# A new order of work and 163 matmuls without use in TensorE's planned pauses, in an eight-core graph and attention kernel

### What is the reference?

```python
def gnn(node_features, edge_features, adj, weight, bias):
    neighbor_node_features = adj @ node_features
    neighbor_edge_features = jnp.einsum('ij,ji->i', adj, edge_features)[:, None]
    support = jnp.concatenate((node_features, neighbor_node_features, neighbor_edge_features), axis=1)
    return support @ weight + bias

def ffn(x, ...):                      # nh = ne = 4, d = 32
    sx = jnp.einsum('bsh,ndh->bnsd', x, hl_w) + hl_b[None, :, None, :]
    q = jnp.einsum('bnsd,neod->bneso', sx, wq)
    k = jnp.einsum('bnsd,nod->bnso', sx, wk)
    v = jnp.einsum('bnsd,nod->bnso', sx, wv)
    scores = jnp.einsum('bnesd,bntd->bnest', q, k) * d ** 0.5 + causal
    qkv = jnp.einsum('bnest,bntd->bnesd', jax.nn.softmax(scores, axis=-1), v)
    out = jnp.transpose(qkv, (0, 1, 3, 2, 4)).reshape(b, nh, s, ne * d)
    gs = jax.nn.softmax(jnp.einsum('bnsf,nef->bnse', out, gate_w) + gate_b[None, :, None, :], axis=-1)
    mixed = jnp.einsum('bnsed,bnse->bnsd', out.reshape(b, nh, s, ne, d), gs)
    hn = layernorm(mixed + resid, ln_g, ln_b)
    ...
    hx = jax.nn.relu(fx @ fc1_w.T + fc1_b)
    hx = layernorm(hx @ fc2_w.T + fc2_b + fx, fnorm_g, fnorm_b)
    fg = jax.nn.softmax(fout @ fgate_w.T, axis=-1)
    return (fout.reshape(b, s, nh, d) * fg[..., None]).reshape(b, s, h)

x = x + gnn(_layernorm(x), adj, adj, weight, bias)     # x (2048, 128), adj (2048, 2048)
x = x + ffn(_layernorm(x)[None], ...)[0]
```

### What was edited?

Four things change. The ranks that decide ties have other values, and the rank of the chain of groups goes from 0.7 to 0.9. A task on VectorE is planned 0.1 us after an input from another engine, and each closing task of the first half 0.5 us later after such an input. Wherever the plan has TensorE waiting for 0.4 us or longer, the pause is filled with matmuls of 0.215 us planned length, 163 in all: an identity in bf16 times 512 columns of zeros, written to a PSUM bank that is free by the plan, or, if none is, added to a bank in which an accumulation is open. A small tile of zeros is set at the start for them.

```diff
--- before.py
+++ after.py
@@ -81,12 +81,17 @@
 
 
 RANKS = {
-    "chunk": (3.3, 1), "cmax": (1.4, 0), "scores": (5.8, 1), "exp": (-0.7, 2), "pv": (5.1, 2), "add_pair": (4.4, 0),
-    "sums": (2.6, 2), "turn_max": (5.2, 1), "max_rows": (1.6, 2), "row_max": (-0.5, 0), "edge": (-0.9, 1), "acc":
-    (4.9, 2), "turn": (-0.2, 0.5), "base": (-0.8, 1), "values": (2.3, 0), "logits": (4.8, 0.5),
+    "chunk": (3.7, 0.5), "cmax": (1.8, 0), "scores": (5.2, 1), "exp": (0.6, 2), "pv": (4.9, 2), "add_pair": (3.3, 2),
+    "sums": (-0.4, 0), "turn_max": (4.4, 1), "max_rows": (1.9, 0), "row_max": (0.2, 0), "edge": (-1.1, 0), "acc":
+    (4.9, 1), "turn": (8.0, 0.5), "base": (3.9, 0), "values": (2.2, 2), "logits": (0.3, 1),
 }
 CHAIN = ("x1", "rstd", "refine", "xn2", "xn2_b", "norm", "xn2T", "features", "sxT", "keys", "queries", "hi_k", "lo_k",
          "hi_q", "lo_q", "edge_sum", "nbr", "group", "cols", "v")
+
+
+FINISH = ("mix_turn", "gate_shift", "gate_exp", "shared", "centred1", "square1", "var1", "rstd1", "normed1", "fx_turn",
+          "fxT", "nonzero", "fc1", "hidden", "hidden_m", "fc2", "fc_out", "back", "centred2", "square2", "var2", "rstd2",
+          "normed2", "out_turn", "foutT", "fout", "out_logits", "out_shift", "out_exp", "result")
 
 
 def query_group(name):
@@ -102,7 +107,7 @@
 
 def rank_of(name, rank):
     if name[0] in CHAIN:
-        return 0.7
+        return 0.9
     first, more = RANKS.get(name[0], (rank, 0.0))
     return first + more * query_group(name)
 
@@ -263,12 +268,26 @@
 
 
 HOP = 0.1
+
+LEAD = {"PE": 0.0, "ACT": 0, "DVE": 0.1, "POOL": 0.0, "SP": 0.0}
+
+LAST_LEAD = 0.5
+
+FILL_US, FILL_FROM, FILL_PART = 0.215, 0.4, 1.0
 SLACK = {"PE": 0, "ACT": 0, "DVE": 0, "POOL": 0.0, "SP": 0.0}
 
 
 ANY = ("S0", "S1", "C", "A0", "A1")
 
 OPENED = {"S0": None, "S1": None, "C": None, "A0": ("nbr", 2), "A1": ("nbr", 3)}
+
+
+def fill_target(busy, opened, end, at, open_groups):
+
+    for bank in ANY:
+        if not busy[bank] and end.get(opened[bank], 0.0) <= at:
+            return bank, opened[bank]
+    return (open_groups[-1], None) if open_groups else (None, None)
 
 
 def schedule(todo):
@@ -280,7 +299,8 @@
     opened = dict.fromkeys(("M0", "M1", "O", *ANY))
     busy = {bank: bool(first) for bank, first in OPENED.items()}
     turns, unmet, then, ready = {}, {}, {}, {}
-    for name, (on, _, after, claim, _, _, _) in todo.items():
+    fills, open_groups = 0, []
+    for name, (on, _, after, claim, _, _, _) in list(todo.items()):
         if claim and claim != "ANY":
             turns.setdefault(claim, []).append(name)
         unmet[name] = len(after)
@@ -306,6 +326,27 @@
         (_, _, start), name, bank = best
         del ready[name]
         on, us, _, claim, free, lag, _ = todo[name]
+        if on == "PE":
+            pause = FILL_PART * (start - clock["PE"]) if start - clock["PE"] >= FILL_FROM else 0.0
+            while pause >= FILL_US:
+                target, before = fill_target(busy, opened, end, clock["PE"], open_groups)
+                if target is None:
+                    break
+                fill = ("fill", fills, target in open_groups)
+                todo[fill] = ("PE", FILL_US, [], None, None, 0.0, 0)
+                order["PE"].append(fill)
+                bank_of[fill], given[fill] = target, before
+                clock["PE"] += FILL_US
+                end[fill] = clock["PE"]
+                pause -= FILL_US
+                fills += 1
+            kind = name[0]
+            if kind == "acc" and name[2] in (0, BLOCKS - 1):
+                (open_groups.append if name[2] == 0 else open_groups.remove)(f"A{name[1] % 2}")
+            if kind == "pv" and TILES[name[1]][1] == 0:
+                open_groups.append("O")
+            if kind == "sums" and TILES[2 * name[1]][1] == GT * TILES[2 * name[1]][0] + GT - 2:
+                open_groups.remove("O")
         order[on].append(name)
         clock[on] = start + us
         end[name] = clock[on] + HOP + lag
@@ -324,8 +365,10 @@
         for other in then.get(name, ()):
             unmet[other] -= 1
             if not unmet[other]:
-                both = todo[other][0] == "SP"
-                ready[other] = max(end[a] - (todo[a][5] if both and todo[a][0] == "SP" else 0.0) for a in todo[other][2])
+                to = todo[other][0]
+                late = LEAD[to] + (LAST_LEAD if len(other) > 1 and other[0] in FINISH and other[1] < HALVES - 1 else 0.0)
+                ready[other] = max(end[a] - (todo[a][5] if to == todo[a][0] == "SP" else 0.0) + (late if todo[a][0] != to else 0.0)
+                                   for a in todo[other][2])
     if len(end) < len(todo):
         raise ValueError("some tasks can never start")
     return order, end, bank_of, {name: before for name, before in given.items() if before}
@@ -358,7 +401,7 @@
         w = {name: pack[:, s0:s0 + n] for name, (s0, n) in PACK.items()}
         ident, ident_bf = sb("ident", [P, P]), sb("ident_bf", [P, P], BF16)
         masks, masks_bf = sb("masks", [P, OT + QK]), sb("masks_bf", [P, OT + QK], BF16)
-        ones, eps = sb("ones", [P, P]), sb("eps", [P, 2])
+        ones, eps, zero_bf = sb("ones", [P, P]), sb("eps", [P, 2]), sb("zero_bf", [P, 2], BF16)
         blocks = sb("blocks", [P, BLOCK_RING, BLOCK_TILES, GW])
         strips = sb("strips", [P, STRIP_RING, GW])
         x1 = sb("x1", [P, NT, H])
@@ -462,7 +505,7 @@
                     sp.dma_start(pack[:, PACK_FIRST:PACK_W], a["weights"][:, PACK_FIRST:PACK_W]).then_inc(rest_w_in, 16)
                     sp.dma_start(masks[:], a["token_masks"]).then_inc(masks_in, 16)
                 elif kind == "key_ones":
-                    sp.wait_ge(const_steps, 5)
+                    sp.wait_ge(const_steps, 6)
                     sp.dma_start(keys[KR:KR + 4, :, :].bitcast(F32).rearrange("r h (b c) -> r (h b) c", c=P),
                                  ones[KR:KR + 4, :].unsqueeze(1).to_broadcast([4, NH * NT, P])).then_inc(key_ones_in, 16)
                 elif kind == "block":
@@ -505,7 +548,8 @@
             pool.memset(eps[:, 0:1], GNN_EPS).then_inc(const_steps, 1)
             pool.memset(eps[:, 1:2], FFN_EPS).then_inc(const_steps, 1)
             pool.memset(ones[:], 1.0).then_inc(const_steps, 1)
-            pool.wait_ge(const_steps, 5)
+            pool.memset(zero_bf[:], 0.0).then_inc(const_steps, 1)
+            pool.wait_ge(const_steps, 6)
             for m in (ident_bf, ident):
                 pool.affine_select(out=m[:], in_=m[:], compare_op=ALU.not_equal, fill=1.0, base=0,
                                    pattern=[[-1, P]], channel_multiplier=1).then_inc(consts, 1)
@@ -779,7 +823,7 @@
                 return last
 
             act.preload_act_table_set("natural_log_exp_and_others")
-            act.wait_ge(const_steps, 5)
+            act.wait_ge(const_steps, 6)
             for name in ORDER["ACT"]:
                 kind = name[0]
                 if kind == "masks":
@@ -915,6 +959,13 @@
                     last = pe.matmul(banks["C"][:], ident_bf[:], ident_bf[:].unsqueeze(1).to_broadcast([P, GT, P]),
                                      start=True, stop=True)
                     last.then_inc(s["warm"], 1)
+                elif kind == "fill":
+
+                    bank = claim(name)
+                    pe.wait_ge(const_steps, 6)
+                    adds = name[2]
+                    pe.matmul(bank[:], ident_bf[:], zero_bf[:, 0:1].to_broadcast([P, GW]), start=not adds, stop=not adds,
+                              skip_group_check=True).then_inc(s["fill"], 1)
                 elif kind == "turn":
                     g = name[1]
                     bank = claim(name)
```

### What does the profiler show before the change?

One profiled execution on the slowest core, in us unless ns is written; L12 is line 12 of the kernel. 1 busy time (PEld: TensorE's weight loads), 2 busy tenths in 40 slices (PEclk: granted clock), 3 DMA queues, 4 the chain that ended last, 5 costly groups with the idle time before them and its releaser, 6 DMA issues.

```text
span 269.0 us, 3804 instructions; the slowest of 8 cores (260.0 to 269.0 us)
## 1 busy us (share of the span) xinstructions
PE 217.4 (81%) x1205; PEld 124.9 (46%) x1205; DVE 169.1 (63%) x440; ACT 103.4 (38%) x228; POOL 88.9 (33%) x75
## 2 busy tenths in 40 slices
PE   5298674498979999998799969999969997997031
PEld 1153332244654554654694635875535654446011
DVE  2769952662778887588859795478994236301734
ACT  2232110025911278057915880144433565440121
POOL 3367773334371453001005121015361355540000
PEclk9689999579997999999569985569985589586555
DMA  6999999859569679000000000000000000000000
GB/s 165 267 306 330 348 287 169 326 185 308 195 234 296 242 213 317 3 5 0 4 0 15 2 0 0 2 1 0 2 0 2 1 0 2 10 4 0 0 0 10
DMA packets 12551, 28.58 MB, mean 106 GB/s; under 512 B 1396, under 2 KB 4084, under 8 KB 12532
## 3 DMA queue, kind: packets, MB, share of 16 engines
q1 hardware_dynamic: 12532, 28.34, 34.5%
HBM read 27.94 MB, written 0.26 MB: 105 GB/s over the span
## 4 chain that ended last, share of the span: by engine, by line
PE 58%; DVE 20%; DMA 8%; ACT 7%; issue 3%; SPq 2%; POOL 1%; POOLq 0%; DVEq 0%
PE bank_A L947 14%; PE bank_O L1045 6%; DMA blocks<-adj_turned 5%; PE bank_O L1054 4%; DVE chunk_max L650 4%; PE bank_A L1032 4%; DMA strips<-adj_rows 4%; PE bank_S L1032 3%; PE bank_S L1011 3%; PE bank_A L1011 3%; ACT keys L838 2%; DVE strips L600 2%; DVE keys L637 2%; ACT queries L845 2%; PE bank_C L1011 2%
## 5 line engine op out<-in xcount | busy, mean ns | idle before, releaser
L947 PE MATMUL bank_A<-blocks,xn 128*128 128x512 f32 x128 | 65.8, 649 | 7.7 <-DMA blocks<-adj_turned 7.7
L548 POOL TENSOR_TENSOR probs<-probs 128x1024 f32<-128x1024 f32 (+2 forms) x20 | 38.5, 1927 | 101.3 <-ACT probs L869 61.1
L539 POOL TENSOR_TENSOR col_sums<-col_sums,strips 128x512 f32<-128x512 f32 (+3 forms) x36 | 41.7, 1159 | 47.2 <-DVE edge_parts L600 46.0
L600 DVE CUSTOM_DVE_ANT_0 strips<-strips,blocks 128x512 f32<-128x512 f32 (+3 forms) x40 | 32.8, 828 | 23.0 <-DMA strips<-adj_rows 22.8
L947 PEld LDWEIGHTS bank_A<-blocks,xn 128*128 128x128 f32 x128 | 25.1, 207 | 33.1 <-issue 23.3
L1045 PE MATMUL bank_O<-probs,v_all 128*32 128x256 f32 (+3 forms) x320 | 27.0, 419 | 0.8 <-ACT probs L869 0.6
L869 ACT ACTIVATE probs<-bank_A 128x512 f32<-128x512 f32 (+3 forms) x33 | 17.8, 543 | 18.1 <-PE bank_A L1032 17.9
L650 DVE TENSOR_REDUCE chunk_max<-bank_S 128x1 f32<-128x512 f32 (+1 forms) x33 | 20.9, 637 | 5.8 <-PE bank_S L1011 5.5
L869 ACT ACTIVATE probs<-bank_S 128x512 f32<-128x512 f32 (+3 forms) x32 | 16.7, 523 | 15.8 <-PE bank_S L1032 15.5
L650 DVE TENSOR_REDUCE chunk_max<-bank_A 128x1 f32<-128x512 f32 (+1 forms) x29 | 17.8, 622 | 4.7 <-PE bank_A L1011 4.6
L838 ACT ACTIVATE keys<-bank_M 32x512 fp32r<-32x512 f32 x32 | 18.8, 589 | 4.3 <-PE bank_M L983 3.8
(11 more groups left out here) (155 smaller groups left out, 331.5 us busy)
## 6 DMA issues: line engine op xcount, KB each, us to landing
blocks<-adj_turned SPq DMA_DIRECT2D x32, 512.0 KB, 8.6
strips<-adj_rows SPq DMA_DIRECT2D x28, 256.0 KB, 9.2
x<-x_tokens SPq DMA_DIRECT2D x4, 256.0 KB, 8.6
strips<-adj_rows SPq DMA_DIRECT2D x4, 192.0 KB, 5.8
pack<-weights SPq DMA_DIRECT2D x1, 653.5 KB, 16.3
strips<-adj_rows SPq DMA_DIRECT2D x4, 128.0 KB, 7.0
strips<-adj_rows SPq DMA_DIRECT2D x4, 64.0 KB, 8.0
pack<-weights SPq DMA_DIRECT2D x1, 256.0 KB, 9.5
```

The lines of the kernel that those rows point to most:

```text
L539: pool.tensor_tensor(col_sums[:, g % 2, first:GW], col_sums[:, g % 2, first:GW], strips[:, u % STRIP_RING, first:GW], ALU.add).then_inc(s[ ...
L548: pool.tensor_tensor(total, total, more, ALU.add).then_inc(s["add_pair"], 1)
L600: dve.tensor_tensor_reduce(out=strip, in0=strip, in1=blocks[:, n % BLOCK_RING, j % BLOCK_TILES, cols], scale=1.0, scalar=0.0, op0=ALU.mult ...
L947: last = pe.matmul(bank[:], xn[:, first + j, :], blocks[:, n % BLOCK_RING, j, :], start=i == 0 and j == 0, stop=i == BLOCKS - 1 and j == B ...
```

### What were the times without the change?

| | us |
|---|---|
| median of 2 runs | 269.6 (267.57 to 271.64) |
| profiled execution, its own time | 270.76 |
| its span, slowest of 8 cores | 269.0 |
| spans of the 8 cores | 260.0 to 269.0 |
| TensorE matmul busy | 217.4 (81%), 1205 matmuls |
| VectorE busy | 169.1 (63%) |
| ScalarE busy | 103.4 (38%) |
| GpSimd busy | 88.9 (33%) |
| mean granted clock of the eight cores | 0.803 to 0.843 |

### What was expected?

The prediction took the kernel, where the change acts, as bounded by TensorE at a reduced granted clock. It summed 269.6 us less 7 (clock regained) and less 2 (closing chain) to about 261 us, between 253 and 270 us.

### Did it help?

The edit saved 8.4% of the run time.

| | before | after |
|---|---|---|
| median, us | 271.54 (10 runs) | 250.34 (11 runs) |
| range of the runs, us | 267.57 to 275.73 | 245.96 to 254.06 |
| ratio to before | | 0.9165, 95% interval 0.9071 to 0.9258 |
| mean granted clock of the eight cores | 0.803 to 0.843 | 0.946 to 0.993 |

The kernel is 8.35% faster: 21.2 us by the medians, 22.7 us by the ratio. The ratio compares only the undisturbed (fast) runs of both kernels, so it is not the quotient of the two medians (0.922). The page of the kernel after, of its slowest core (core 2), has busy shares in part 1 and the granted clock in tenths for 40 slices in part 2; the costliest group of fills stands in part 5.

The account below looks back on a forecast made before the run.

Parts of the forecast that it names:

- bounded by TensorE at a reduced clock: From 110 to 240 us: TensorE busy 120 of 130 us, its low granted clock costing 27 us in all.
- only a fifth to a third of the 27 us comes back: From 110 to 240 us the low clock costs 27 us; 5 to 9 us were counted as recoverable, VectorE limiting the rest.
- The term of about 7 us in the sum: The 7 us taken off 269.6 us for the clock regained between 110 and 240 us, from a range of 5 to 9.
- The bound: From 110 to 200 us VectorE is busy 70.7 of 90 us, so it becomes the limit soon after TensorE speeds up.
- the fills cover only pauses which the plan foresees: Pauses from VectorE running later than planned stay open and the new order must shrink them; called the weak step, no size.
- the full clock saves 2 to 3 us in the closing part: Closing chain: some twelve TensorE steps at half clock lie on the path; full clock would save 2 to 3 us.
- this term of about 2 us: The 2 us taken off 269.6 us for the closing chain at full clock.
- fills in the wait for the normalised rows fit: Closing part: about 27 fills of 0.215 us, 5.8 us at full clock, fit the 6.8 us wait.
- the fills at the start cost little: At the start TensorE waits for transfers, so fills there cost little; no size given.
- a clock already low when fills begin: Strongest way to end slower: 27 closing fills take 11.6 us against a 6.8 us wait; kernel about 276 us.

### Why was the prediction wrong in size?

The main cause of the measured gain is that TensorE's granted clock no longer falls to its lower level behind short waits in the attention stage. It is shown by two runs that differ in one thing: with the new order and 29 fills of 512 columns in the planned pauses between the end of the transfers and the last row maxima the kernel took 251.15 us, and with the same 29 fills cut to 8 columns 264.36 us (271.4 and 273.0 us for the kernel before beside them). In the traces of the two, on core 4 of each, the granted clock in the three stretches of 10 us from 160 to 190 us is 1.00 throughout against 0.50, 0.50 and 0.79. The one core that kept 1.00 there with the narrow fills had a span of 243.2 us, and the seven others 251.3 to 259.5 us.

Point by point:

- That the kernel is bounded by TensorE at a reduced clock, and that the fills repair this: right. The page before shows it, the clock at 5 or 6 tenths in 11 of the last 20 slices, and the trace after shows it gone on most cores. The Trainium skill, "TensorE: Matmul & The Clock Gate", section "Part 1: The HAM clock gate", says that the default state is throttled and activity releases it. By this rule a wait costs more than its length, and in that the trace agrees: in the new order without fills TensorE idled for 2.2 us between 150 and 154 us, and then ran at the lower clock, 1.2 GHz, to 180 us and beyond. That activity releases it, the trace does not bear out there: TensorE was busy for all of the 20 us from 160 to 180 us and the clock stayed at 0.50, and the measurement decides.
- That only a fifth to a third of the 27 us comes back, because VectorE becomes the limit: wrong, and this is the step that failed. The term of about 7 us in the sum measured three times that. On core 4, busy time times (1 - clock) gives 21.9 us lost to the clock between 110 and 240 us, and the stage from the last adjacency matmul to the last attention sums fell by 21.2 us, from 124.2 to 103.0. Runs with the same order split it. The new order without fills took 118.2 us for this stage, 6.0 us less than before, and of the 118.2 us the low clock cost 18.0 us (worked out in the same way, in stretches of 5 us). With 29 fills in the middle and nothing else changed the stage took 103.0 us at a clock of 1.00: 15.2 of the 18.0 us came back. The bound was read from 110 to 200 us on the slowest core, where VectorE was busy for 70.7 of 90 us, and laid on the whole. But 13.0 of the 27 us were lost between 200 and 240 us, where VectorE was busy for 15.6 of 40 us and could not be the limit. In the first stretch the bound holds only for the row maxima: VectorE, on core 4, was busy for 73.9 of the 90 us before and 72.8 after, and the stage up to the last row-maximum reduction shortened by just 5.7 us. But TensorE had other work to do with the time. Between 160 and 200 us it was busy for 40.0 of 40 us, VectorE for 27.9, and ScalarE for 22.0 instead of 14.5; so attention work was done earlier, and the other 15.5 us came behind the last reduction.
- That the fills cover only pauses which the plan foresees, and the new order must shrink the others: right, and it can be priced, if roughly. With fills in the old order the kernel took 0.961 of the time before (interval 0.9455 to 0.9764), with the new order alone 0.961 (0.9337 to 0.9884), with both 0.9165. Ten fills put by hand into the one wait of 2.2 us for the row maxima, which the old plan does not have, brought the old order with fills from 0.961 to 0.945. In its trace the clock then fell only behind a wait of 1.6 us for the first half's normalised rows (an equal wait 12 us earlier had left it at 1.00); that such waits explain the rest was not tried. The wait of 2.2 us has a reason that the plan does not know: just ahead of it two VectorE operations of 16 columns took 1.98 and 1.52 us beside GpSimd's additions, as shown in the last section.
- That the full clock saves 2 to 3 us in the closing part: too much. From the second half's row sums to the last operation the time on core 4 is 21.6 us in the kernel before and also with fills in the middle alone, and 21.3 us with all fills, so this term of about 2 us measured 0.3 us. The fills there earn 1.3 us in the later steps and give 1.0 us back, because the eleven ahead of the gate's logits last longer than the pause. The estimate was read from the slowest core, whose clock fell within the gate's logits; on core 4 it fell only behind them, where TensorE has little to do.
- That fills in the wait for the normalised rows fit: right. By the plan of the new order there are 29, not 27. On core 4 they took 6.48 us (the trace shows 28 of them), and 0.93 us of waiting was left.
- That the fills at the start cost little: right. The last adjacency matmul starts at 114.0 us with all fills, at 113.6 us without any and at 115.0 us with the 29 in the middle alone.
- That a clock already low when fills begin would make the kernel slower: it did not come about. The nearest thing is core 2 in the profile of the changed kernel. Its clock fell at about 169 us, in the first half's gate logits, while five other cores kept 1.00 with the same program and two dipped for a few us; it ended at 250.8 us, against 241.6 to 245.0 us for the others.

### What carries over to other kernels?

Where the granted clock of TensorE is low in stretches in which TensorE is busy all the time, look at what it did just before the fall: waits that sum to about two microseconds can cost several times their length (2.2 us of idling within 4 us were followed by some 30 us at half clock here), and useless matmuls that stream many columns, put into it, buy that back (14 us here for 29 of them). Fill where the engine is the limit afterwards; the 134 fills in front of work that waits for transfers or for VectorE earned next to nothing (250.34 us with all 163, 251.15 us with the 29 alone), and fills longer than the pause cost their excess. And bound a gain stretch by stretch: an engine that would be the next limit in one stretch says nothing of another.

### What did the runs show of the hardware?

A small VectorE operation can take as long as the GpSimd operation beside it. In the trace of the changed kernel, core 2, the same operation in the first and in the second half's closing part, and the GpSimd operation that ran beside the first:

```profile
218.75 2.43 POOL L592 TENSOR_TENSOR probs<-probs 128x1024 f32<-128x1024 f32 x1 [0.86 <-ACT probs L913]
...
218.99 2.34 DVE L791 TENSOR_TENSOR fout<-mixed,pack 128x128 f32<-128x128 f32 x1
```

```profile
245.78 0.29 DVE L791 TENSOR_TENSOR fout<-mixed,pack 128x128 f32<-128x128 f32 x1
```

The one beside GpSimd took 2.34 us and ended 0.15 us after it; alone it took 0.29 us. The Trainium skill, "SBUF — State Buffer", section "SBUF: two separate sides", calls the pair that the two engines share an exclusive lock that an operation of VectorE with two SBUF inputs needs too while GpSimd reads SBUF. The trace agrees here.

The same thing stands ahead of the wait of 2.2 us in the kernel before. On its slowest core, core 3:

```profile
196.05 4.12 POOL L548 TENSOR_TENSOR probs<-probs 128x1024 f32<-128x1024 f32 x2 [4.63 <-PE bank_O L1045]
...
196.46 1.98 DVE L687 TENSOR_TENSOR gate_logit<-gate_logit,pack 128x16 f32<-128x16 f32 x1
...
198.68 1.52 DVE L689 TENSOR_TENSOR gate_shift<-gate_logit,gate_max 128x16 f32<-128x16 f32 x1
200.12 0.16 DVE L657 TENSOR_REDUCE neg_max<-chunk_max 128x4 f32<-128x16 f32 x1
```

The two gate operations take 0.18 us each in the second half, where GpSimd is idle, so they come 3.1 us late here, and with them the row maxima (`neg_max`), which TensorE waits for until 200.42 us. In the changed kernel GpSimd's additions do not run beside them in the first half either, and they take 0.17 us each on core 4. How much of the new order's gain comes from keeping the two engines apart was not tried.

The clock also differs between cores that run the same program. In the profile of the changed kernel one core of eight (core 2) fell to 0.50 for the ten us from 170 to 180 us. It lost the clock in the gate's logits, a run of small matmuls with 16 and 4 columns, each with a full weight load, and with no wait in front of it:

```profile
168.48 0.36 PE L1119 MATMUL bank_M<-ident,row_sums 128*128 128x4 f32 x2
...
169.15 0.50 PE L1117 MATMUL bank_M<-pack,heads_out 128*128 128x16 f32 x2
169.49 0.57 PE L1119 MATMUL bank_M<-ident,row_sums 128*128 128x4 f32 x2
```

This stretch has no idle time in the trace and still ended at the lower clock; that it is the cause of the fall was not tested.
